# The two dense stages of an eight-stage kernel: rank-32 factors in strips and column blocks, and a norm folded into a centred weight

### Which function is being tuned?

```python
def _layernorm(x, axis=-1, eps=1e-05):
    m = jnp.mean(x, axis=axis, keepdims=True)
    v = jnp.var(x, axis=axis, keepdims=True)
    return (x - m) / jnp.sqrt(v + eps)
...
def _L1_ffn_ref(x, w_freq_real, w_freq_imag, bias):
    w = jax.lax.complex(w_freq_real, w_freq_imag)
    x_freq = jnp.fft.fft(x, axis=-1)
    y_freq = jnp.einsum('bnd,do->bno', x_freq, w)
    y = jnp.real(jnp.fft.ifft(y_freq, axis=-1))
    return y + bias
...
def _L3_ffn_ref(x, U1, V1, b1, U2, V2, b2):   # U1 128x32, V1 32x512, U2 512x32, V2 32x128
    P = jnp.einsum('bsd,dr->bsr', x, U1)
    H = jax.nn.gelu(jnp.einsum('bsr,rf->bsf', P, V1) + b1)
    Q = jnp.einsum('bsf,fr->bsr', H, U2)
    return jnp.einsum('bsr,rd->bsd', Q, V2) + b2
...
    x = x + jnp.tanh(g_ffn[1]) * _L1_ffn_ref(_layernorm(x, axis=-1), ...)
...
    x = x + jnp.tanh(g_ffn[3]) * _L3_ffn_ref(_layernorm(x, axis=-1), ...)
```

### What was edited?

The one function for both stages becomes two, with every group unrolled. Spectral stage: TensorE transposes the raw x; the mean is taken out of the weight (each column of the weight less its mean), and the deviation, times the gate, becomes the scalar of the last VectorE operation, one per tile, that adds to x. The bias is added after that by GpSimd. Moments, transposed x and accumulators are doubled. Low-rank stage: U1 is tiled four times side by side, so that its product stands four times over, in strips of 32 partitions; each strip is multiplied with a quarter of V1 (32 rows); the four products with U2 go to four column blocks of 32; V2 is tiled four times one below the other, so that the last product also sums the blocks. The five steps are pipelined over five groups, most of them with one buffer. The removed body of `dense` stands above and is left out here.

```diff
-    res("l3f_w1", [P, 512])
-    res("l3f_w2", [P, 4, D])
+    res("l3f_u1", [P, P]), res("l3f_v1", [P, P]), res("l3f_u2", [P, 4, 32]), res("l3f_v2", [P, D])
...
-            T.matmul(pw, u1t, v1, start=True, stop=True)
-            for j in range(4):
-                T.matmul(pn[:, j * D:(j + 1) * D], u2t[:, j * P:(j + 1) * P], v2, start=True, stop=True)
...
-            V.tensor_copy(c.w["l3f_w1"][:, :], c.ps[:, 2, :])
-            V.tensor_copy(c.w["l3f_w2"][:, :, :].rearrange("p j c -> p (j c)"), c.ps[:, 3, :])
...
-def dense(c, d, layer):
...
+def spectral(c, d):
...
+    xT = [w([GT]) for _ in range(2)]
+    gc, mean = w([D]), w([P])
+    st, mv, rstd = [w([TG, 6]) for _ in range(2)], [w([TG, 2]) for _ in range(2)], [w([TG]) for _ in range(2)]
+    ps_t, acc, ps_g = [c.ps[:, i, :] for i in range(2)], [c.ps[:, 2 + i, :] for i in range(2)], c.ps[:, 4, 0:D]
...
         @block.gpsimd
         def _(pool):
+            def deviation(g):
+                r = rstd[g % 2]
+                pool.wait_ge(moments, g + 1)
+                need(pool, added, g - 1)
+                G.tensor_tensor(r, mv[g % 2][:, :, 1], c.w["eps"][:, 0:TG], ALU.add).then_inc(eps_added, 1)
+                pool.wait_ge(eps_added, g + 1)
+                G.tensor_tensor(r, r, c.w["half"][:, 0:TG], ALU.pow).then_inc(powered, 1)
+                pool.wait_ge(powered, g + 1)
+                G.tensor_tensor(r, r, bc(c.w["tg"][:, 5], 1, TG), ALU.mult).then_inc(scale_ready, 1)
+            def bias(g):
+                pool.wait_ge(added, g + 1)
+                G.tensor_tensor(xg(g), xg(g), bc(c.w["rows"][:, 2, :], 1, TG), ALU.add).then_inc(biased, 1)
+            G.memset(mean, 1.0 / D).then_inc(mean_in, 1)
+            deviation(0), deviation(1)
+            for g in range(n):
+                if g + 2 < n:
+                    deviation(g + 2)
+                bias(g)
         @block.tensor
         def _(te):
+            def turn(g):
+                need(te, t_out, g - 1)
+                for t in range(TG):
+                    last = T.transpose(ps_t[g % 2][:, t * P:(t + 1) * P], c.w["x"][:, g * TG + t, :], c.w["ident"][:, :])
                 last.then_inc(t_ready, 1)
+            turn(0)
+            te.wait_ge(mean_in, 1)
+            T.matmul(ps_g, mean, c.w["l1f_g"][:, :], start=True, stop=True).then_inc(gc_full, 1)
+            turn(1)
+            te.wait_ge(gc_in, 1)
+            for g in range(n):
                 te.wait_ge(t_out, g + 1)
+                need(te, added, g - 1)
+                for t in range(TG):
+                    last = T.matmul(acc[g % 2][:, t * D:(t + 1) * D], xT[g % 2][:, t * P:(t + 1) * P], gc, start=True, stop=True)
                 last.then_inc(y_ready, 1)
+                if g + 2 < n:
+                    turn(g + 2)
         @block.scalar
         def _(act):
+            for g in range(n):
                 act.wait_ge(t_ready, g + 1)
+                need(act, y_ready, g - 1)
+                A.activation(xT[g % 2], ps_t[g % 2], ACT.Copy).then_inc(t_out, 1)
         @block.vector
         def _(ve):
+            def take_moments(g):
+                need(ve, scale_ready, g - 1)
+                for t in range(TG):
+                    last = V.bn_stats(st[g % 2][:, t, :], c.w["x"][:, g * TG + t, :])
+                last.then_inc(bn, 1)
+                ve.wait_ge(bn, g + 1)
+                V.memset(c.pause[:, 0:1], 0.0)
+                for t in range(TG):
+                    last = V.bn_aggr(mv[g % 2][:, t, :], st[g % 2][:, t, :])
+                last.then_inc(moments, 1)
+            take_moments(0)
+            ve.wait_ge(gc_full, 1)
+            V.tensor_tensor(gc, c.w["l1f_g"][:, :], ps_g, ALU.subtract).then_inc(gc_in, 1)
+            take_moments(1)
+            for g in range(n):
+                if g + 2 < n:
+                    take_moments(g + 2)
                 ve.wait_ge(y_ready, g + 1)
+                ve.wait_ge(scale_ready, g + 1)
+                for t in range(TG):
+                    x = c.w["x"][:, g * TG + t, :]
+                    last = V.scalar_tensor_tensor(out=x, in0=acc[g % 2][:, t * D:(t + 1) * D], scalar=rstd[g % 2][:, t:t + 1], in1=x,
+                                                  op0=ALU.mult, op1=ALU.add)
+                last.then_inc(added, 1)
...
+def low_rank(c, d):
...
+    hn = [w([TG, P]) for _ in range(2)]
+    hT, low, up = w([GT]), w([GT]), w([GT])
+    hid = w([4, GT])
+    st, mv, rstd = [w([TG, 6]) for _ in range(2)], [w([TG, 2]) for _ in range(2)], [w([TG]) for _ in range(2)]
+    ps_t, ps_p, ps_q, acc = (c.ps[:, i, :] for i in (0, 1, 2, 3))
+    ps_h = [c.ps[:, 4 + j, :] for j in range(4)]
+    u1, v1, u2, v2 = (c.w["l3f_" + k] for k in ("u1", "v1", "u2", "v2"))
...
+        @block.gpsimd
...
+            def bias(g):
+                pool.wait_ge(ready, g + 1)
+                G.tensor_tensor(xg(g), xg(g), bc(c.w["rows"][:, 4, :], 1, TG), ALU.add).then_inc(biased, 1)
+            deviation(0)
+            for g in range(n):
+                if g + 1 < n:
+                    deviation(g + 1)
+                bias(g)
+        @block.tensor
+        def _(te):
+            def turn(g):
+                te.wait_ge(ready, g + 1)
+                need(te, t_out, g)
+                for t in range(TG):
+                    last = T.transpose(ps_t[:, t * P:(t + 1) * P], hn[g % 2][:, t, :], c.w["ident"][:, :])
+                last.then_inc(t_ready, 1)
+            def lower(g):
+                te.wait_ge(t_out, g + 1)
+                need(te, p_out, g)
+                T.matmul(ps_p, u1[:, :], hT, start=True, stop=True).then_inc(p_ready, 1)
+            def widen(g):
+                te.wait_ge(p_out, g + 1)
+                need(te, h_out, g * 4)
+                for j in range(4):
+                    rows = slice(j * R, (j + 1) * R)
+                    last = T.matmul(ps_h[j], v1[rows, :], low[rows, :], start=True, stop=True)
+                last.then_inc(h_ready, 1)
+            def lower_again(g):
+                te.wait_ge(h_out, g * 4 + 4)
+                need(te, q_out, g)
+                for j in range(4):
+                    last = T.matmul(ps_q[j * R:(j + 1) * R, :], u2[:, j, :], hid[:, j, :], start=True, stop=True)
+                last.then_inc(q_ready, 1)
+            def finish(g):
+                te.wait_ge(q_out, g + 1)
+                need(te, added, g)
+                for t in range(TG):
+                    last = T.matmul(acc[:, t * D:(t + 1) * D], up[:, t * P:(t + 1) * P], v2[:, :], start=True, stop=True)
+                last.then_inc(y_ready, 1)
+            for i in range(-4, n):
+                if 0 <= i:
+                    finish(i)
+                if 0 <= i + 1 < n:
+                    lower_again(i + 1)
+                if 0 <= i + 2 < n:
+                    widen(i + 2)
+                if 0 <= i + 3 < n:
+                    lower(i + 3)
+                if i + 4 < n:
+                    turn(i + 4)
+        @block.scalar
+        def _(act):
+            def take_hT(g):
+                act.wait_ge(t_ready, g + 1)
+                need(act, p_ready, g)
+                A.activation(hT, ps_t, ACT.Copy).then_inc(t_out, 1)
+            def take_low(g):
+                act.wait_ge(p_ready, g + 1)
+                need(act, h_ready, g)
+                A.activation(low, ps_p, ACT.Copy).then_inc(p_out, 1)
+            def gelu(g, j):
+                if j == 0:
+                    act.wait_ge(h_ready, g + 1)
+                    need(act, q_ready, g)
+                A.activation(hid[:, j, :], ps_h[j], ACT.Gelu_apprx_tanh, bias=c.w["l3f_b1"][:, j:j + 1]).then_inc(h_out, 1)
+            for i in range(-4, n):
+                for j in range(4):
+                    if 0 <= i + 2 < n:
+                        gelu(i + 2, j)
+                if 0 <= i + 3 < n:
+                    take_low(i + 3)
+                if i + 4 < n:
+                    take_hT(i + 4)
+        @block.vector
+        def _(ve):
...
+            def scale(g):
+                ve.wait_ge(scale_ready, g + 1)
+                need(ve, t_ready, g - 1)
+                for t in range(TG):
+                    last = V.tensor_scalar(hn[g % 2][:, t, :], c.w["x"][:, g * TG + t, :], mv[g % 2][:, t, 0:1], rstd[g % 2][:, t:t + 1],
+                                           ALU.subtract, ALU.mult)
+                last.then_inc(ready, 1)
+            def take_up(g):
+                ve.wait_ge(q_ready, g + 1)
+                need(ve, y_ready, g)
+                V.tensor_copy(up, ps_q).then_inc(q_out, 1)
+            def add(g):
+                ve.wait_ge(y_ready, g + 1)
+                ve.wait_ge(biased, g + 1)
+                V.scalar_tensor_tensor(out=xg(g), in0=acc.rearrange("p (t c) -> p t c", c=D),
+                                       scalar=c.w["tg"][:, 7:8], in1=xg(g), op0=ALU.mult, op1=ALU.add).then_inc(added, 1)
+            take_moments(0)
+            for i in range(-4, n):
+                if i + 5 < n:
```

(134 more changed lines are left out.)

### What did one profiled run look like?

How to read it: one execution, slowest core, us unless ns; L and a number is a source line. 1 busy time by engine, 2 the same in 40 slices (tenths; PEclk the granted TensorE clock), 3 DMA queues, 4 the chain that set the end, 5 groups by cost and what they waited for, 6 DMA issues and landing times. The chain is left out here.

```text
span 3485.9 us, 73820 instructions
## 1 busy us (share of the span) xinstructions
PE 3194.5 (92%) x26410; PEld 2250.5 (65%) x26410; DVE 2319.7 (67%) x6096; ACT 1511.4 (43%) x2832; POOL 1169.9 (34%) x1359
## 2 busy tenths in 40 slices
PE   5999879999999999669998999999999999999978
PEld 3666535455556666447676888888866666666646
DVE  3666655666645555558877777777677877787733
ACT  2655511111115556236663333333255555555533
POOL 3555310000005555334430000000056665666532
PEclk9999989999999999769998999999999999999989
DMA  4000056566560000011102333333200000000001
GB/s 148 8 9 9 3 162 183 151 191 178 161 162 9 8 9 7 1 47 25 25 18 92 102 101 98 98 99 104 92 16 7 9 7 9 7 9 7 5 16 33
DMA packets 109400, 211.52 MB, mean 61 GB/s; under 512 B 18608, under 2 KB 28976, under 8 KB 108752
## 3 DMA queue, kind: packets, MB, share of 16 engines
q1 hardware_dynamic: 104848, 200.26, 19.4%
q10 hardware_dynamic: 4416, 9.59, 0.9%
HBM read 198.24 MB, written 5.77 MB: 59 GB/s over the span
## 5 line engine op out<-in xcount | busy, mean ns | idle before, releaser
L355 PE MATMUL ps<-parts 96*128 96x512 f32 (+1 forms) x1568 | 668.7, 426 | 12.9 <-DVE work L1663 7.4
L357 PE MATMUL ps<-parts 96*128 96x512 f32 (+1 forms) x1568 | 618.1, 394 | 0.0
L356 PE MATMUL ps<-parts 96*128 96x512 f32 (+1 forms) x1568 | 616.3, 393 | 0.0
L325 POOL TENSOR_TENSOR rstd<-mv,eps 128x4 f32<-128x4 f32 x144 | 30.0, 208 | 1374.8 <-DVE mv L308 1374.7
L740 ACT ACTIVATE work<-ps 128x512 f32<-128x512 f32 x512 | 305.8, 597 | 394.2 <-PE ps L357 367.5
L355 PEld LDWEIGHTS ps<-parts 96*128 96x128 f32 (+1 forms) x1568 | 296.5, 189 | 107.7 <-issue 43.7
L1616 ACT ACTIVATE work<-ps 128x512 f32<-128x512 f32 x272 | 162.5, 597 | 454.0 <-PE ps L357 453.8
L703 PEld LDWEIGHTS ps<-work 64*64 64x64 f32 x8192 | 221.6, 133 | 207.8 <-issue 207.8
L357 PEld LDWEIGHTS ps<-parts 96*128 96x128 f32 (+1 forms) x1568 | 295.8, 189 | 67.0
L849 DVE TENSOR_REDUCE work<-work 128x8 f32<-128x512 f32 (+1 forms) x256 | 175.6, 686 | 232.4 <-ACT work L752 232.0
L356 PEld LDWEIGHTS ps<-parts 96*128 96x128 f32 (+1 forms) x1568 | 297.6, 190 | 44.8
(11 more groups left out here) (282 smaller groups left out, 5700.3 us busy)
## 6 DMA issues: line engine op xcount, KB each, us to landing
work<-gate_rows SPq DMA_DIRECT2D x128, 512.0 KB, 5.6
work<-expert_rows SPq DMA_DIRECT2D x512, 128.0 KB, 2.9
work<-gate_rows SPq DMA_DIRECT2D x128, 256.0 KB, 7.6
work<-in_ctxT SPq DMA_DIRECT2D x72, 192.0 KB, 2.3
out<-x SPq DMA_DIRECT2D x16, 256.0 KB, 2.3
work<-work SPq DMA_DIRECT2D x224, 16.0 KB
work<-work SPq DMA_DIRECT2D x16, 128.0 KB, 3.2
early<-in_l0f_w ACTq DMA_DIRECT2D x1, 1536.0 KB, 13.9
```

The source lines that it names most:

```text
L355: T.matmul(out, lh, rh, start=True, stop=False)
L356: T.matmul(out, lh, rl, start=False, stop=False)
L357: return T.matmul(out, ll, rh, start=False, stop=True)
```

### What were the times without the change?

| what | value |
|---|---|
| time, median of 3 runs | 3493.46 us (3490.92 to 3500.74) |
| the profiled execution's own time | 3487.68 us |
| its span in the trace | 3485.9 us, mean granted TensorE clock 0.968 |
| busy in the span | PE 3194.5, DVE 2319.7, ACT 1511.4, POOL 1169.9 us |
| spectral stage, first moments to last add | 1433.15 to 1520.21 us, adds 5.1 to 5.2 us apart |
| low-rank stage, first moments to end of span | 3335.16 to 3485.9 us, adds 8.5 us apart |

### What happened to the run time?

Faster: a run takes 2.9% less time than it did.

The kernel after takes 3394.47 us (median, 3394.07 to 3395.67), the kernel before, timed beside it, 3492.19 us. The ratio is 0.9712, with a 95% interval of 0.9700 to 0.9724: 98 us, or 2.9%, less.

| stretch | before | after | difference |
|---|---|---|---|
| start to the spectral stage (setup and three stages) | 1433.15 | 1429.72 | -3.4 |
| spectral stage | 87.87 | 47.26 | -40.6 |
| the three stages between | 1814.14 | 1823.77 | +9.6 |
| low-rank stage, to the end of the span | 150.74 | 91.05 | -59.7 |

A forecast was written before the change was run, and what follows sets the result against it. It took the spectral stage as bound by one chain per group and the low-rank stage by TensorE. Gains of 34 and 44 us, 78 off 3493, gave 3415 us, between 3397 and 3443 in 8 of 10 cases.

The forecast's parts named there:

- the overlap of four narrow products: Low-rank stage: if narrow products overlap as the 64x64 ones do, four strips or column blocks cost about 1.1 us, not 3.4.
- the end of VectorE's wait: Spectral stage: VectorE's 1.41 us wait for GpSimd's reciprocal deviation leaves the chain; the stage gets 34 us shorter.
- Four strips or blocks cost about 1.1 us instead of 3.4: Low-rank stage: four narrow products overlap and take about 1.1 us together instead of 3.4.
- A low-rank group is a loop of 5.4 us: Low-rank stage: single-buffered hid and gelu banks close a loop of second lowering, widening, four gelus and handovers, 5.4 us.
- Filling takes about 22 us: Low-rank stage: pipeline filling, partly at low clock, about 22 us, fifteen groups 81 less the last's saving, end 7; about 107.
- The loop bounds the group: Low-rank stage: the 5.4 us loop sets a group's time, while TensorE needs some 4.7 us.
- The forecast of 4.7 us for TensorE's work: Low-rank stage: with narrow products overlapping, TensorE needs some 4.7 us a group.
- The spectral stage is set by GpSimd, 3.1 us a group, 53 us in all: Spectral stage: GpSimd has most to do, with gaps about 3.1 us a group; the stage takes about 53 us, not 87.
- The clock may stay at 0.54: Low-rank stage: at 0.54 clock TensorE's work would be near 8.7 us a group, gaining nothing there (about 3458 us).
- the forecast of 78 us: Whole kernel: the total gain, 34 us in the spectral stage plus 44 in the low-rank stage.

### Why the kernel got faster, and by more than predicted

**The main cause.** The low-rank stage fell from 150.7 to 91.1 us, and with it alone the kernel took 3431.35 us against 3496.6. It was bound by TensorE at full clock, and the strips and column blocks took that work away: four 32-row or 32-column products now take 1.07 and 0.99 us. With the same pipeline and the same factors, but each product on the same strip or block, they took 3.63 and 3.55 us, a group 9.76 us at full clock against 8.5 before and 4.68 now, the stage 195.9 us (part of it at a lower clock), and the kernel 3498.1 us. Without the overlap, the pipelining and the factors lose; what the overlap would gain in the old order no run shows. By "TensorE: Matmul & The Clock Gate" of the Trainium skill, in Part 3 on packing small matmuls, products on different 32-row groups run at the same time, with a measured speedup of 3.07 for four; here four strips gained 3.4 (3.63 / 1.07).

**The second cause.** The spectral stage fell from 87.9 to 47.3 us. With that part alone the kernel took 3454.66 us against 3496.6. Its old chain held VectorE's wait for GpSimd and the transposes in every group, at half clock. Taking the moments two groups ahead with doubled buffers, but with the norm still applied before the transposes, gave 58.9 us: 29.0 of the 40.6 us. The other 11.6 came only with the norm folded into the weight and the last add, but not all of it is the folding's own. The unfolded stage ran at half clock until some 40 us in, at 3.61 us a group, and then at 2.86 at full clock, where the folded one takes 2.75. Nine groups at 0.75 us more are 6.8 us of clock, an estimate; about 5 us are left for the folding.

**The prediction, step by step.** It foresaw the direction and both mechanisms, the overlap of four narrow products and the end of VectorE's wait, but said 3415 us with 3397 as the lower end of its range, and 3394.5 was measured. The terms were off in size, mostly two of the low-rank stage:

- *Four strips or blocks cost about 1.1 us instead of 3.4.* Right, a little high: 1.07 and 0.99.
- *A low-rank group is a loop of 5.4 us: second lowering 1.1, widening 1.1, four gelus 2.95, handovers 0.2.* This is the first step that failed. The loop is there, as the gelus' results have one buffer, but a group takes 4.68 us. The gelus were charged at 0.69 us each plus a gap, from a trace in which each waited for its own product. Standing ready, four take 2.42 us, so they start 0.58 us apart, and it is 2.48 us to the next lowering: 0.47 us a group less than charged; the products and handovers are 0.2 less. Over 15 groups, 5.4 against 4.68 us are 10.8 us. "ScalarE: Activation LUTs" of the Trainium skill (section "What ACT_TABLE_LOAD costs") gives 280 ns + 0.833 ns an element with a bias column, and an overlap of 93 ns for instructions back to back; for 512 elements that would be an estimate of 0.61 us apart. The trace shows 0.58.
- *Filling takes about 22 us, then fifteen groups less what the last saves, then 7 us for the end.* This is the second that failed, nearly as large. Counted to the first group's second lowering, behind which fifteen groups' time is left, it took 13.0 us, 9 us less than forecast; TensorE's clock was full 10 us into the stage. Fifteen groups of 4.68 us are 70.2, and the end took 7.8 us; the last groups saved nothing where some 3 us were taken off. In all 91 us where 107 were forecast, and a gain of 59.7 us instead of 44.
- *The loop bounds the group.* True by 0.16 us only. The forecast of 4.7 us for TensorE's work was nearly the measured 4.52; a second bound of almost the same size stood behind the first. With the second lowering taken out of the loop a group took 4.76 us, as VectorE's add then came so late that the last product had to wait for the accumulator.
- *The spectral stage is set by GpSimd, 3.1 us a group, 53 us in all.* Right engine: 2.75 us a group with GpSimd never idle, since its four instructions of 0.20, 1.02, 0.20 and 1.27 us run on almost without gaps, where gaps of 0.4 us in all had been allowed; the stage takes 47.3. Off by 6 us.
- *The clock may stay at 0.54.* It did not: 1.00 in the steady part of both stages. But the worry was sound, as with the products one at a time the low-rank stage had 0.83, and the spectral stage with the norm not folded in 0.65.
- *Nothing said of the setup and the stages between.* The setup got 3.4 us shorter without the products and copies that built the full weights: the first stage started at 48.9 us instead of 52.4. In the three stages between, 9.6 us came back. From the forecast of 78 us, 15.7 more in the low-rank stage, 6.6 in the spectral stage and 3.4 in the setup, and 9.6 less between, make the 94.1 by which the spans differ.

**What stays open.** Why the stages between take 9.6 us longer. 6.1 us of it are in the first of them, where the granted clock is 0.96 from 40 us and dips to 0.91 in stretches of 20 us from 80 us after its start; in the kernel before it stays at 1.00 from 40 to 180 us. Each kernel was traced once, but the two lengths come back: 340.7 us in the kernel before and with the norm not folded in, 346.7 to 346.9 in all five kernels with the folded spectral stage, also with a start some us later. The two with 340.7 had TensorE mostly at half clock in the spectral stage. But with the old spectral stage and the new low-rank one, at half clock too, it took 345.2 us, so what TensorE did right before does not decide alone. That it sets when the dips begin is argued from a table, not shown.

### What carries over to other kernels?

Where a stage is bound by TensorE and a product has 32 rows or 32 columns, lay four of them on different strips or blocks: the factored form pays only with that overlap. In a pipeline of several engines, take what back-to-back instructions of one engine cost from a stretch where they are back to back, and compute every engine's own sum beside the loop: here the two bounds were 0.16 us apart, so removing one could buy next to nothing, and the new order made VectorE's add late and cost 0.08 us a group. When two orders are compared, look at the clock of each: the order without the folded norm took 3.61 us a group at half clock and 2.86 at full clock. A gain in one stage should be checked in the stages behind it, where a tenth of this one came back.

### What did the runs show of the hardware?

- TensorE can be busy without a break in the trace and still lose its clock. With 32-row and 32-column products one at a time it was busy for all of 10 us and had 0.60 of its clock, after 30 us at 1.00 and 10 us at 0.89; in another such stretch a full-width product took 2.08 instead of 1.13 us. With four at a time the clock was 1.00 from 10 us into the stage for 70 us.
- At 0.54 of the clock before, the spectral stage had TensorE busy for half of the time; after, it kept 1.00 with TensorE busy for 6.0 of 10 us. Two stretches of the kernel after (length, busy and count of PE, PEld, DVE, ACT and POOL, clock, DMA share, GB/s):

```profile
1429.72:1439.72 10.00, 8.71 (x59) 8.12 (x60) 9.45 (x60) 3.58 (x6) 7.25 (x15) 0.84 0.01 2
...
1449.72:1459.72 10.00, 5.96 (x47) 5.36 (x48) 8.02 (x47) 1.79 (x3) 9.45 (x15) 1.00 0.01 3
```

  The new stage opens with raw transposes, the mean's product and the first products close together (8.7 of 10 us busy), and the clock rises there. The unfolded one, 4.75 of its first 10 us busy, then stayed at 0.50 for 30 us while TensorE was busy for 8.1, 8.5 and 7.9 of 10 us. Which difference between the two makes the clock rise, no run tests.
